# Neighbourhood-attention kernel: projections and attention strips joined into one block, TensorE's loop begun at the first strip

### Which function is being tuned?

```python
# x: (2, 64, 64, 128) f32; NH = 4 heads of HD = 32, window K = 7 x 7
def layer0(x):
    y = group_norm(x, 32 groups)
    q, k, v = split(y @ w_qkv + b_qkv); q *= HD ** -0.5
    attn = softmax(q . k[7x7 neighbours] + rpb)        # per head and query
    return x + (attn . v[7x7 neighbours]) @ w_proj + b_proj
t = tokens(layer0(x))                                  # (2, 4096, 128)
t = t + linear_attention(layer_norm(t))                # causal, elu + 1
t = t + sigmoid_rnn(batch_norm(layer_norm(t) @ ffn_W.T), ffn_V)
```

### Which lines change?

Every engine now has one block: the front's functions are called at its start, and the engines go straight on to the strips. The tensors that both stages use moved into memory outside the front's own (`x_b`, and places in `x_place`), and the projections' banks are taken over by name. TensorE's written-out passes go, and its loop starts at pass 0; that pass does every step, and those without data yet work on what lies in the memory, while the semaphores are raised ahead by as much. The scores of strip 1 move from between the projections into pass 0. Strip 0's values are loaded between the stores of the front, and strip 0's leftover probabilities are gathered there. In the front itself: three banks instead of two for the turned groups; group 7 is turned twice, so that its statistics read the bank; the first average comes one group earlier; groups 13 to 15 are turned between the first projections; products of zeros stand ahead of and between the first turns; the biases' small loads stand later in their queue, behind the position table's; and in the last group the values are projected first.

```diff
+                def load_sync(sp):
...
+                    for g in range(FIRST_STORES):
+                        sp.wait_ge(v_out, g + 1)
+                        store_values(sp, g)
+                        if g == FIRST_STORES - VS:
...
+                            load_values(sp, 0)
...
+                    def turn(g):
+                        pe.wait_ge(x_in[g], 16)
+                        if g >= 3:
+                            pe.wait_ge(xt_ready, g - 2)
+                        if g == GB - 1:
+
+                            turn_to(g, pr_q).then_inc(turned_twice, 1)
+                        turn_to(g, ps_t[g % 3]).then_inc(transposed, 1)
...
+                    for i in range(3):
+                        idle_product(384)
+                    pe.wait_ge(ident_in, 16)
+                    for g in range(EARLY):
+                        turn(g)
+                        if g < GB:
+                            idle_product(128)
+                        if g == GB + 2:
+                            average(0)
+                    shift_biases(0)
+                    for g in range(NG):
+                        project(g)
+                        if EARLY + g < NG:
+                            turn(EARLY + g)
+                        if g == NG - 5:
+
+                            pe.wait_ge(weights1_ready, 1)
+                            pe.wait_ge(folded, B * FOLDS)
+                            score(pe, -1, 1)
+                        if g == 4:
+                            average(1)
+                        if g == 6:
+                            shift_biases(1)
+                        if g == GB:
+                            turn_weights()
...
-                    turn_main(0, 0)
-                    for n in range(1, 2):
-                        turn_rest(n, n % 2)
-                        score(pe, n, n % 2)
-                        weigh(n, n % 2)
-                        turn_main(n, n % 2)
-
-                    pe.wait_ge(o_cleared, 1)
-                    with pe.Fori(1, STRIPS // 2) as r:
+                    load_tensor(pe)
+
+                    pe.wait_ge(v_out, NG)
+                    pe.wait_ge(q_out, NG)
+                    pe.wait_ge(k_out, NG)
+
+
+                    with pe.Fori(0, STRIPS // 2) as r:
                         for s in range(2):
                             n = r * 2 + s
                             turn_rest(n, s)
...
-                    sp.sem_inc(v_in[1], BIASED)
-                    sp.wait_ge(v_border_set, 16 * 4 * B)
-                    sp.wait_ge(v_cleared, 1)
-                    for n in range(STRIPS):
-                        if n % SB == 0:
+                    load_sync(sp)
+                    for g in (NG - 3, NG - 2):
+                        sp.wait_ge(v_out, g + 1)
+                        store_values(sp, g)
+                    for n in range(1, STRIPS):
+                        if n == SB:
                             for s in range(VT):
-                                sp.wait_ge(v_stored[n // SB][s], 64 * (GB // VT))
-                        load_values(n)
-
-                        if n < 2:
-                            store_values(sp, NG - 2 + n)
+                                sp.wait_ge(v_stored[1][s], 64 * (GB // VT))
+                        load_values(sp, n)
+                        if n == 1:
+                            sp.wait_ge(v_out, NG)
+                            store_values(sp, NG - 1)
```

More of the change, by code:

```diff
@@ L215, in neighborhood_attention_linear_attention_rnn_kernel @@
             negmax = x_place[:, PROBS:PROBS + 4 * NH].rearrange("p (n g h) -> p n g h", n=2, g=2)
+            AFTER = PROBS + 4 * NH
+            probs_rest = x_place[:, AFTER:AFTER + 4 * NH * REST].rearrange("p (n g k) -> p n g k", n=2, g=2)
+            x_b = sb("x_b", [128, T])
+            MAINS, RESTS, OUTS = VS * NB * VC, 4 * 128, 4 * C
+            v_main = x_b[:, 0:MAINS].rearrange("p (s j c) -> p s j c", s=VS, j=NB)
+            rest_t = x_b[0:NH * REST, MAINS:MAINS + RESTS].rearrange("p (n g q) -> p n g q", n=2, g=2)
+            o_n = x_b[:, MAINS + RESTS:MAINS + RESTS + OUTS].rearrange("p (n g c) -> p n g c", n=2, g=2)
+            o_t = x_b[:, MAINS + RESTS + OUTS:MAINS + RESTS + OUTS + 2 * QR * W].rearrange("p (n q) -> p n q", n=2)
+            v_in = [sem(f"v_in{i}") for i in range(VS)]
+            weighed = sem("weighed")
+            gathered = sem("gathered")
             pb = banks(whole)
@@ L270, in place_keys, with gather, load_values @@
                 nc.gpsimd.tensor_copy(k_now[:, n % 2], k_map[:, b, r:r + KR, :]).then_inc(k_placed, 1)
+            def gather(pool, n, g):
+                pool.wait_ge(exponentiated[g], n + 2)
+                last = nc.gpsimd.tensor_copy(probs_rest[:, n % 2, g, :].rearrange("p (h k) -> p h k", h=NH),
+                                             probs[:, n % 2, g, :, FIRST:KEYS])
+                if g == 1:
+                    last.then_inc(gathered, 1)
+            def load_values(sp, n):
+                b, r, s = n // SB, n % SB, n % VS
+                if n > 0:
+                    sp.wait_ge(weighed, n - VS + 2)
+                win = v_windows[b, 1, r * QR, :]
+                sp.dma_start(v_main[:, s], bass.AP(win.tensor, win.offset,
+                                                   [[VC, 128], [HP * KC * VC, NB], [1, VC]]))\
+                    .then_inc(v_in[s], 16)
+                for h in range(NH):
+                    sp.dma_start(v_rest[h * REST + NEW:(h + 1) * REST, s, :, h * HC:(h + 1) * HC],
+                                 bass.AP(win.tensor, win.offset + MAIN * VC + h * HC,
+                                         [[VC, REST - NEW], [HP * KC * VC, NB], [1, HC]]))\
+                        .then_inc(v_in[s], 16)
+            FIRST_STORES = NG - 3
             def store_values(sp, g):
@@ L305, in neighborhood_attention_linear_attention_rnn_kernel @@
                 toeplitz = sb("toeplitz", [128, NH, KEYS])
[L308 to L311, removed]
+                ps_t, ps_g = (ps_s[0], ps_s[1], ps_s[3]), ps_s[2]
+                EARLY = NG - 3
+                pr_q = pb("pr_q", [128, G])
+                pr_k = pb("pr_k", [128, G])
+                pr_v = [pb(f"pr_v{i}", [128, TG, C]) for i in range(2)]
                 def x_cols(g):
@@ new lines, in load_tensor, with turn_to, average, shift_biases @@
+                def load_tensor(pe):
+                    def turn(g):
[5 more added lines that the diff above has]
+                        turn_to(g, ps_t[g % 3]).then_inc(transposed, 1)
+                    def turn_to(g, bank):
+                        to = bank[:].rearrange("p (i n) -> p n i", i=TG)
+                        for i in range(TG):
+                            last = nc.tensor.transpose(to[:, i * 128 // TG:(i + 1) * 128 // TG, :],
+                                                       res[:, g * TG + i, :], ident[:])
+                        return last
+                    def average(b):
+                        if b == 0:
+                            pe.wait_ge(mean_in, 16)
+                        pe.wait_ge(gn_step, b * GN_STEPS + 3)
+                        if b > 0:
+                            pe.wait_ge(folded, b * FOLDS)
+                        nc.tensor.matmul(ps_g[:, 0:2], gm[:], moments[:, b, :], start=True, stop=True)\
+                            .then_inc(gn_group, 1)
+                    def shift_biases(b):
+                        pe.wait_ge(gn_step, b * GN_STEPS + GN_STEPS)
+                        for m in range(2):
+                            nc.tensor.matmul(ps_g[:, 2 + m:3 + m], wqkv[:, m * C:(m + 1) * C], gshift[:, b:b + 1],
+                                             start=True, stop=True)
+                        nc.tensor.matmul(ps_g[:, C:2 * C], gshift_cols[:, b, :], wqkv[:, 2 * C:3 * C],
+                                         start=True, stop=True).then_inc(bias_mm, 1)
+                    def in_order(bank):
+                        return bank[:].rearrange("p (n i) -> p i n", i=TG)
+                    def project_values(g):
+                        if g >= 2:
+                            pe.wait_ge(v_out, g - 1)
+                        for i in range(TG):
+                            last = nc.tensor.matmul(pr_v[g % 2][:, i, :], x_cols(g)[:, i * 128:(i + 1) * 128],
+                                                    wn[:, g // GB, 2 * C:3 * C], start=True, stop=True)
+                        last.then_inc(v_mm, 1)
+                    def project(g):
+                        b = g // GB
+                        if g % GB == 0:
+                            pe.wait_ge(folded, b * FOLDS + 1)
+                        pe.wait_ge(xt_ready, g + 1)
+                        cols = x_cols(g)
+                        if g == NG - 1:
+                            project_values(g)
+                        if g > 0:
+                            pe.wait_ge(q_out, g)
```

(186 more changed lines are left out.)

434 lines of the change are left out of this document (109 added, 325 removed).

### What did one profiled run look like?

How to read it: one execution, slowest core, us unless ns; L and a number is a source line. 1 busy time by engine, 2 the same in 40 slices (tenths; PEclk the granted TensorE clock), 3 DMA queues, 4 the chain that set the end, 5 groups by cost and what they waited for, 6 DMA issues and landing times. The chain is left out here.

```text
span 409.0 us, 17486 instructions
## 1 busy us (share of the span) xinstructions
PE 385.4 (94%) x6815; PEld 317.1 (78%) x6815; DVE 283.8 (69%) x1289; ACT 284.2 (69%) x687; POOL 182.3 (45%) x292
## 2 busy tenths in 40 slices
PE   4799998699999999999988999999999989999996
PEld 3566665688989898888865887888878865499996
DVE  2753235479999999999985687686776999702334
ACT  3546566478888888888857667767667567577664
POOL 9595542445555565655274432523424386200000
PEclk9899999899999999999998999999999999999999
DMA  7975554777565656666500011010010129001234
GB/s 214 290 188 173 173 184 146 200 173 169 130 163 135 161 139 161 139 151 147 119 2 3 26 40 37 26 53 26 26 51 26 53 55 406 5 0 51 104 116 141
DMA packets 81090, 47.06 MB, mean 115 GB/s; under 512 B 22096, under 2 KB 76816, under 8 KB 80800
## 3 DMA queue, kind: packets, MB, share of 16 engines
q1 hardware_dynamic: 77952, 45.44, 40.2%
q0 software_dynamic: 1408, 0.71, 1.1%
q10 hardware_dynamic: 1696, 0.53, 0.6%
HBM read 29.34 MB, written 17.08 MB: 114 GB/s over the span
## 5 line engine op out<-in xcount | busy, mean ns | idle before, releaser
L259 ACT ACTIVATE x_place<-x_place 128x140 f32<-128x140 f32 x256 | 84.2, 400 | 19.4 <-DVE x_place L250 17.8
L250 DVE CUSTOM_DVE_ANT_0 x_place<-ps_s,bias_tab 128x140 f32<-128x140 f32 x256 | 59.5, 298 | 3.7 <-PE ps_s L239 3.7
L929 POOL TENSOR_SCALAR states<-states 128x512 f32<-128x512 f32 x15 | 22.4, 1494 | 65.1 <-ACT states L1272 65.1
L894 POOL COPY probs_rest<-x_place 128x80 f32<-128x80 f32 x64 | 16.4, 256 | 61.5 <-ACT x_place L259 61.5
L239 PE MATMUL ps_s<-k_now,q_now 32*32 32x140 f32 x2112 | 36.8, 290 | 0.0
L984 PE MATMUL ps_key<-ident,x_place 128*124 128x128 f32 x256 | 33.9, 276 | 1.1 <-PEq L344 1.1
L1013 PE MATMUL ps_o<-v_rest,rest_t 80*32 80x132 f32 x512 | 28.9, 288 | 4.7 <-issue 3.8
L1019 PE MATMUL ps_o<-v_main,main_t 124*32 124x33 f32 x2048 | 31.1, 197 | 0.0
L1019 PEld LDWEIGHTS ps_o<-v_main,main_t 124*32 124x32 f32 x2048 | 31.1, 112 | 0.0
L270 POOL COPY k_now<-key_place 128x700 f32<-128x700 f32 x32 | 24.6, 768 | 13.4 <-POOLq L344 13.4
L984 PEld LDWEIGHTS ps_key<-ident,x_place 128*124 128x124 f32 x256 | 29.4, 141 | 1.3 <-issue 1.2
(11 more groups left out here) (215 smaller groups left out, 1104.4 us busy)
## 6 DMA issues: line engine op xcount, KB each, us to landing
v_main<-v_windows SPq DMA_DIRECT2D x32, 528.0 KB, 4.0
v_windows<-value_place SPq DMA_DIRECT2D x32, 132.0 KB
res<-in_x SPq DMA_DIRECT2D x16, 256.0 KB, 5.4
t_map<-res SPq DMA_DIRECT2D x16, 256.0 KB, 2.3
chunked<-t_map SPq DMA_DIRECT2D x2, 2048.0 KB, 9.5
out<-res SPq DMA_DIRECT2D x7, 512.0 KB, 2.7
v_windows<-value_place SPq DMA_DIRECT2D x32, 99.0 KB
v_rest<-v_windows SPq DMA_DIRECT2D x128, 16.5 KB, 3.3
```

Source lines behind the costliest of these rows:

```text
L250: nc.vector.tensor_tensor_reduce(out=probs[:, n % 2, g, h, :], in0=ps_s[h][:, g * KEYS:(g + 1) * KEYS], in1=bias_tab[:, rows, g, h, :], sc ...
L259: last = nc.scalar.activation(probs[:, n % 2, g, h, :], probs[:, n % 2, g, h, :], ACT.Exp, bias=negmax[:, n % 2, g, h:h + 1], scale=-1.0)
L929: nc.gpsimd.tensor_scalar(expo[:, s, 0, :], expo[:, s, 0, :], 1.0, None, ALU.min)\
```

### How long did it take before?

| what | before |
|---|---|
| median of 3 runs | 409.67 us (408.26 to 410.98) |
| profiled execution, its own time | 410.82 us |
| its span | 409.0 us |
| TensorE matmuls, busy share | 94% |
| VectorE, ScalarE, GpSimd busy share | 69%, 69%, 45% |
| mean granted TensorE clock | 0.987 |

### What did the forecast say?

TensorE was taken to bound the projections, VectorE the later passes. The front, projections, removed hole and two added passes summed to 3.2 us gained at pass 2, plus a few tenths for late values: 406.2 us, range 403.3 to 409.2 us.

### Did it help?

Run time went down by 0.76%.

| | before | after |
|---|---|---|
| median | 409.26 us (20 runs) | 406.11 us (20 runs) |
| ratio, 95% interval | | 0.9924 (0.9906 to 0.9941) |
| profiled execution, its own time | 410.82 us | 406.06 us |
| its span | 409.0 us | 404.3 us |
| mean granted TensorE clock | 0.987 | 1.000 |

What follows compares the result with a forecast made beforehand.

Steps and rivals of the forecast that it cites:

- the likelier outcome: Whole kernel: a time within 1% of the kernel before, given a chance of 0.50, against 0.42 for faster and 0.08 slower.
- The hole behind the projections comes from the join and from strip 0's values: Behind the projections: 1.05 us for joining the blocks and 3.06 us of TensorE waiting, most likely for values; both causes go.
- Projections begin about 1.9 us earlier: In the front: three fewer groups turned ahead and the average a group earlier start the projections about 1.9 us sooner.
- Three turns cost 1.8 us between the projections, and one set of scores leaves, 1.1 us: Between the projections: three turns of some 0.6 us each add 1.8 us; one set of scores leaving saves 1.11 us.
- Two full passes take 8.22 us: In place of the hole: two full passes at 4.11 us each, held by VectorE, 8.22 us together.
- Pass 2 at 75.5 us: At the loop: starting near 67.3 us, pass 2 begins at 75.5 us instead of 78.71 us, 3.2 us gained.
- A few tenths more, as the late values of passes 3 and 4 become a little earlier: In passes 3 and 4: late values come a little earlier, adding a few tenths of a us to the gain.
- The danger that was named: At the loop's start: late bias loads or stores stall TensorE 8 us in sum, its clock falls, time about 415 us.

### Why was the prediction right, and which of its steps missed?

The forecast was 406.2 us, a gain of 3.5 us on the 409.67 us of three runs; the kernel takes 406.11 us, 3.15 us less than the 409.26 us of twenty. The range held, and so did the likelier outcome, a change within 1%. But two steps of the sum missed by about 1.5 us each, in opposite directions, so the closeness of the total is partly luck.

The main cause of the gain is that two things that TensorE waited for now come sooner: x and the folded weights in the front, and strip 0's values behind the projections. The new front alone gave a ratio of 0.9959, the new block and loop alone 0.9972, and both 0.9924. With strip 0's values loaded late again, and all else of the change kept, the ratio was 0.9957: TensorE waited 2.75 us in front of the first weighing and pass 2 started at 78.80 us instead of 74.03 us. (Pass n is round n, from 0, of TensorE's loop over the strips; the kernel before wrote rounds 0 and 1 out.)

- "The hole behind the projections comes from the join and from strip 0's values": right. In the kernel before, TensorE waited 3.06 us there. With the new front but the old blocks it still waited 3.17 us, and 1.04 us at the join.
- "Projections begin about 1.9 us earlier": the direction was right and the size was too small. They begin 3.32 us earlier, at 18.03 us. The prediction counted the three groups turned later and the average one group earlier. It gave the order of the loads no gain and named the later bias loads only as a danger. With w_qkv's 192 KB and the biases put back to the head of GpSimd's queue, and nothing else changed, the projections begin at 19.52 us. So in the traces the loads' order is worth 1.49 us, and the rest 1.83 us, about the term that was forecast. The Trainium skill, page "DMA: Bandwidth & Descriptors", section "Issuing engines are not separate DMA queues", says that transfers started by different engines run on the same 16 DMA engines and interleave. The traces agree: with GpSimd's load of w_qkv started at 6.28 us instead of 1.40 us, in the midst of SyncE's loads of x, those 16 loads were issued in 12.99 us instead of 14.66 us, and the average was made at 14.92 us instead of 16.64 us.
- "Three turns cost 1.8 us between the projections, and one set of scores leaves, 1.1 us": the turns were priced too high. From the first projection to the end of the last it takes 46.5 us in both kernels, where 0.7 us more was forecast. A turn costs 0.44 us there, not 0.6 us, so three cost 1.3 us: with the new front alone, where the scores stay, the projections took 1.35 us longer than before.
- "Two full passes take 8.22 us": 8.42 us (65.61 to 74.03 us). Passes that compute on whatever lies in memory cost their full TensorE time and no more, in this kernel. With the old front and the new loop, though, pass 0 took 6.02 us, with an unexplained stop of 1.43 us in its weighing. The price of a pass was also said to be held by VectorE; but from 100 to 110 us in the kernel before TensorE was busy for all of the 10.00 us and VectorE for 9.60 us, so it is TensorE's own work that fills a pass.
- "Pass 2 at 75.5 us": 74.03 us. The front gave 1.4 us more than forecast and the projections 0.7 us more. Against that the loop started 1.08 us behind the last projection, not 0.6 us, and the two passes took 0.2 us more.
- "A few tenths more, as the late values of passes 3 and 4 become a little earlier": wrong, and in sign. Passes 2 and 3 took 4.24 and 4.94 us and now take 4.98 and 5.53 us, 1.33 us more in sum. TensorE now waits 0.81 us for strip 1's values in pass 2, where it did not wait before, and 1.37 us for strip 2's in pass 3, where it waited 0.77 us. SyncE does issue both loads 5.2 us sooner, but the values take longer to arrive: 7.8 and 7.9 us from the start of their loads to the weighing, instead of at most 6.5 us and 6.1 us. Two things stand in their way. Strip 1's load waits 0.95 us until pass 0 has weighed, on data that does not matter, in the place that the load writes; what this costs was not tested. And strip 2's load stands behind four stores that take 2.48 us of issue, as it did before. With those four stores issued behind that load, pass 3's wait of 1.37 us vanished, and from pass 0 to pass 4 it took 1.39 us less. The time of that kernel, 0.9914 (0.9883 to 0.9944), cannot be told from the change's own. Why the transfers take longer than in the kernel before stays open.
- The danger that was named, stalls of 8 us in sum from late biases and stores and a fall of the clock, did not come: the two waits make 2.2 us, and the granted clock stayed at 1.00.

The sum as measured: 4.68 us gained at pass 2, less 1.33 us in the next two passes, makes 3.35 us at pass 4, and 3.2 us at the last projection of an output. The medians give 3.15 us. The spans' difference of 4.7 us would mislead: 1.5 us of it is a lower clock (0.84 from 215 to 225 us) in the profiled execution of the kernel before.

### What carries over to other kernels?

When a wait is removed, follow the loads that feed the next waits to their landing, and not only to their issue: here they went out 5.2 us sooner and still landed late, so that part of the gain came back as waits two and three passes on. Stores that nobody needs soon should stand behind the loads that somebody does. A pass that computes on data that does not matter still holds its buffers, and a load into them waits for it. In a front that waits for its input, the order of all loads counts, also of those in other queues. When a sum meets the measured time, still compare milestones one by one, since two misses can cancel.

### What did the runs show of the hardware?

- The products of zeros were not needed here. Without them the granted clock was 1.00 from 10 to 20 us as well, and the ratio was the same 0.9924. The kernel before had 0.86 and 0.80 there; with the old order of turns and loads but the new block and loop, and without products of zeros, it was again 1.00. So what lowered it before was not found.
- Behind two waits of about 3 us TensorE's clock fell: to 0.66 of full speed on average from 75 to 80 us in the kernel before (after 3.06 us idle), and to 0.50, which is 1.2 of 2.4 GHz, with strip 0's values late (after 2.75 us idle). Behind the waits of 0.81 and 1.37 us in the changed kernel it stayed at 1.00, and so it did behind one of 2.56 us in the kernel with the old order of loads (1.00 from 80 to 85 us). The Trainium skill, page "TensorE: Matmul & The Clock Gate", section "What's actually happening", says that the array runs at 1.2 GHz when it has been idle and at 2.4 GHz when busy; the row with 0.50 agrees, and the one behind 2.56 us shows that not every long wait brings the lower level. The price shows in the products: eight of the weighing took 0.67 us at the lower clock and 0.43 us at the full one.
